# Entry to the last attention of a two-layer block: DMA order, queue of two loads, and order of the first score pairs

## The chip, the cores and the metric

The kernel is one program on one core of a Trainium2 chip. The metric is the device time in microseconds (us). A core has five engines that run side by side, each in its own program order: PE (TensorE, matmuls into PSUM), ACT (ScalarE), DVE (VectorE), POOL (GpSimd) and SP (SyncE, which here only issues DMAs). They wait for each other by semaphores. A DMA can be issued from SP's queue or from ACT's; in both cases the issuing engine first waits, in its own order, for what the DMA needs.

## The reference, cut to what matters

The whole model is a cross attention, a mixture of experts, a second cross attention, and then a self attention with a second mixture of experts. The change touches only the entry to that self attention (`L1_ffn`): 2 batches of 512 rows, width 128, 16 heads of 8.

```python
xn = layer_norm(x, g1, b1)
q = (xn @ Wq).reshape(B, S, H, dk).transpose(0, 2, 1, 3)
k = (xn @ Wk).reshape(B, S, H, dk).transpose(0, 2, 1, 3)
v = (xn @ Wv).reshape(B, S, H, dk).transpose(0, 2, 1, 3)
scores = jnp.einsum('bhqd,bhkd->bhqk', q, k) / np.sqrt(dk)
attn = jax.nn.softmax(scores, axis=-1)
o = jnp.einsum('bhqk,bhkd->bhqd', attn, v)
o = o.transpose(0, 2, 1, 3).reshape(B, S, D) @ Wo
x = x + o
```

## The kernel before

Every engine's program is written out by hand: a function such as `self_attention` exists once per engine and the calls in it are that engine's order. There is no scheduler. PSUM is six buffers in named rings: S0 and S1 (two banks each), T0, T1, C0, C1. The ring "W" is T0, T1, C1. `claim` on PE waits until the last reader of a buffer has freed it; `filled` on ACT or DVE waits until PE has filled it.

How the last attention is staged. Its queries and keys are split into three bf16 parts each (`qk[i][j]`, i = 0 queries, 1 keys; j = 0, 1, 2). Part 0 is a cast on ACT (`rounding(b, 0)`), the rest of the fp32 number is taken on DVE (`remainders`), part 1 is a cast of that (`rounding(b, 1)`, ACT), and part 2 comes from DVE (`third_parts`). SP then *parks* the parts in a DRAM scratch (`park`, L1716) and reads them back in another layout into `stackq` and `stackk` (`load_stacks`, L1728), 48 rows for each half of the partitions. In this layout one bf16 matmul with 48 rows gives fp32-like scores. `parked[i]` counts the landed DMAs of parking (three for the queries, four for the keys of a batch). `STACK_PARTS` cuts the loads: part 0 is batch 0, two columns of heads (4 DMAs of 96 KB, enough for unit 0), part 1 the other six columns (4 DMAs of 288 KB), parts 2 and 3 are batch 1.

A *unit* is one batch and four heads; there are 8. For each unit there are two passes:

- **Score pairs.** `score_pair` on PE (L719) computes the scores of 128 queries and two heads, two matmuls of 512 columns, into one S buffer; DVE (`pair_maxima`, L1490) takes the row maxima out of it. There are 8 pairs a unit, 64 in all, and only the two S buffers, so PE can be two pairs ahead of DVE.
- **The unit itself.** When all eight maxima of a unit are there, POOL splits them into two bf16 parts (`parts`, L1650 to L1652), PE turns them (`maxima`, L742), ACT copies them out (L1070), and four small DMAs put them as rows 48 and 49 of the stacks (`fill_maxima`, L1736; two DMAs for each of the two parts). Then PE computes the scores again, transposed and with the maximum subtracted by the two extra rows (L790), ACT takes the exponential (L1094), and PE multiplies with the values (L732). `PAIRS[u][kt]` says how many pairs of later units are put at two slots inside step kt of unit u.

The order at the entry. The last thing of the second cross attention is `value_rows(0)` (PE L702, ACT L897). PE then does four *warm* matmuls (`warm`, L320: matmuls of the identity whose result nobody reads), then ten score pairs with three warm matmuls behind each; behind the ninth pair it turns the maxima of unit 0 and transposes the normalised rows of batch 1 (`xt(3, 1)`, L330). Then come queries and keys of batch 1 (`queries_keys(1)`, L696), its value rows, two more pairs, and unit 0. DVE takes 5 maxima, normalises batch 1 (`normalise(3, 1)`, L1154), takes 5 more, does `remainders(1)` (L1196), 2 more, then the slots of unit 0 with `third_parts(1)` (L1206) behind the first slot. ACT does the maxima copy, `xt(3, 1)` (L854), `rounding(1, 0)` (L892), `value_rows(1)`, and then the exponentials of unit 0 with `rounding(1, 1)` behind the first four. Of batch 0, SP parks all parts of the queries ahead of all parts of the keys, loads part 0 and part 1, fills the maxima of unit 0, and then parks batch 1.

Of the kernel before, what the change touches and what calls it, by code (L numbers as in the profile page):

```python
# [36 lines left out]
P = 128  # L37
# [6 lines left out]
def build(nc, t, out):  # L44
    B, S, D = t["x"].shape
    _, T, C = t["ctx_768"].shape
    QT = S // P
    R = T - P
    STRIP = 32
    G4 = 4  # L50
# [4 lines left out]
    HS, DS = 16, 8  # L55
# [10 lines left out]
    with ctx:  # L66
# [83 lines left out]
        def hidden(n, b):  # L150

            if n == 0:
# [42 lines left out]
        TERMS = 6 * DS  # L195
# [53 lines left out]
        kpads_ready = sem("kpads_ready")  # L249
# [9 lines left out]

        block = ctx.enter_context(nc.Block())  # L260
        units = [(b, g) for b in range(B) for g in range(HS // G4)]
        PAIRS = [[(2, 1)] * QT] + [[(1, 1)] * QT] * 3 + [[(1, 1), (1, 1), (1, 0), (1, 0)], [(1, 1)] * QT,
                                                         [(1, 0), (1, 0), (0, 0), (0, 0)], [(0, 0)] * QT]
        PARKS = (3, 4)
        TERM_ROWS = (((0, slice(0, 3)), (1, slice(3, 5)), (2, slice(5, 6))),
# [16 lines left out]
        def taken(eng, key):  # L282

            eng.wait_ge(freed(key), at[key][1] + 1)

        def link(eng, name, ins):
# [2 lines left out]
            ins.then_inc(chain[name], 1)  # L289
            eng.wait_ge(chain[name], links[name])  # L290


        CHUNK = (0, P, 3 * P, 4 * P)
        PIECES = ((0, 0, 0, 0), (1, 0, 0, 64), (0, 1, 1, -32), (1, 1, 1, 32),
# [4 lines left out]
        def _(pe):  # L299
# [14 lines left out]
            def warm(ring, count):  # L314

                bank = RING[ring][uses[ring] % len(RING[ring])]
                if turns[bank]:
                    pe.wait_ge(FREE[bank], turns[bank])
                for _ in range(count):
                    mm(BANK[bank][:, 0:S].rearrange("p (q k) -> p q k", q=QT), identb[:, :],  # L320
                       identb[:, :].unsqueeze(1).broadcast_to([P, QT, P]), start=True, stop=True)
# [401 lines left out]
            def self_attention():  # L723
# [41 lines left out]
                                  start=True, stop=True)  # L765
                    last.then_inc(full(("sproj", b)), 1)

                warm("W", 4)
                for k in range(10):
                    score_pair()  # L770
                    warm("W", 3)
                    if k == 8:
                        maxima(0)
                        xt(3, 1, "W")
                        warm("W", 3)
                queries_keys(1)
                value_rows(1)
                for _ in range(2):
                    score_pair()
                    warm("W", 3)  # L780
                for u in range(len(uu)):
                    b, g = uu[u]
                    if g == 0:
# [60 lines left out]
        def _(act):  # L844
# [134 lines left out]
            def cross1():  # L979
                a = xa[1]  # L980
                exponentials(a, 1)
                for t in range(len(a.tiles)):
                    step(a, t)
                    if t == 2:
                        xt(2, 1)
                    if 3 <= t < 7 and t % 2:
                        query(a, 1, t - 3)
                    if t in (11, 12):
                        rounding(0, t - 11)
                value_rows(0)  # L990

            def gate(n, b):
# [70 lines left out]
            def self_attention():  # L1063
# [14 lines left out]
                    cp(OT[:, b, :], ps[:, :]).then_inc(freed(("onT", b)), 1)  # L1078

                maxima(0)  # L1080
                xt(3, 1)
                rounding(1, 0)
                value_rows(1)
# [46 lines left out]
        def _(dve):  # L1130
# [362 lines left out]
            def self_attention():  # L1493
# [15 lines left out]
                    taken(dve, ("sproj", b))  # L1509
                    statistics(4, b)  # L1510

                pair_maxima(5)
                normalise(3, 1)
                pair_maxima(5)
                remainders(1)
                pair_maxima(2)
                for u in range(len(uu)):
                    b, g = uu[u]
                    for kt in range(QT):
# [151 lines left out]
        def _(sp):  # L1671
# [36 lines left out]
            def park(b):  # L1708


                for i in range(2):
                    for j, to in TERM_ROWS[i]:
                        sp.wait_ge(rounded[i] if j < 2 else thirds[i], (2 * b + j if j < 2 else b) + 1)
                        dst = scratch[b, i, to].rearrange("r p s -> p r s")
                        src = qk[i][j].unsqueeze(1).broadcast_to([P, dst.shape[1], S])
                        sp.dma_start(dst, src).then_inc(parked[i], 16)  # L1716

            def load_stacks(k):
                b, cs = STACK_PARTS[k]
                for i in range(2):  # L1720
                    sp.wait_ge(parked[i], 16 * PARKS[i] * (b + 1))
                    if i == 1:
                        sp.wait_ge(kpads_ready, b + 1)
                    for par in range(2):
                        src = scratch[b, i].rearrange("r (d e c) s -> e (r d) c s", d=DS, e=2)[par]
                        rows_ = slice(64 * par, 64 * par + TERMS)
                        dst = (stackq, stackk)[i][b][rows_, cs, :]
                        sp.dma_start(dst, src[:, cs, :]).then_inc(stacked[k], 16)  # L1728

            def fill_maxima(u):  # L1730
                b, g = units[u]
                taken(sp, ("smT", u))
                for part in range(2):
                    for pair in range(2):
                        m0 = G4 * part + 2 * pair
                        sp.dma_start(stackq[b][48 + part:P:64, 2 * g + pair, :], mT[m0:m0 + 2, u % 2, :])\  # L1736
                            .then_inc(mrow_ready, 16)

            park(0)
            load_stacks(0)  # L1740
            load_stacks(1)
            fill_maxima(0)
            park(1)
            fill_maxima(1)
            load_stacks(2)
            fill_maxima(2)
            load_stacks(3)
            for u in range(3, len(units)):
                fill_maxima(u)
            for b in range(B):  # L1750
                taken(sp, ("dn", 1, b))
                sp.dma_start(out[b].rearrange("(q p) d -> p q d", p=P), x[:, b, :, :]).then_inc(stored, 16)
# [30 lines left out]
```

## Time and profile before

| | |
|---|---|
| median of 3 runs | 396.0 us (389.7, 396.0, 397.56) |
| the profiled execution | 394.43 us |
| its span, first to last instruction | 392.6 us |
| outside the span | 1.83 us |
| PE, DVE, ACT, POOL busy | 358.6, 275.0, 240.3, 52.4 us |
| mean granted PE clock of the span | 0.983 of full speed |
| chain that ended last | PE 66%, DVE 23%, ACT 7% |

The span is cut by time here, from the start of the span. The second cross attention ends at about 241.5 us; the score pairs begin at 243.2, unit 0 at 262.6, and the eight units last until 367. A busy share is a mean over stages with different limits, so the stretch from 229 to 287 us is read by itself: in the timelines of the engines (start, duration, engine, line, operation, count, and in brackets the idle time before it with what ended it), in the chain of work that ended last (start, duration, engine and what, line, count), and in windows of one microsecond with the granted clock. The count of a PE row in the timeline has fp32 matmuls twice, since they run as two passes.

### The profile page before, as it was taken

What the parts mean: (1) busy time and instruction counts of PE and PEld (TensorE: products, weight loads), DVE (VectorE), ACT (ScalarE), POOL (GpSimd) and SP (SyncE); (2) the same over time, 40 slices, a digit from 0 to 9 for tenths busy, and PEclk for the clock granted to TensorE, in tenths of its full rate; (3) what the DMA queues carried; (4) which work ended last, traced back from release to release, by engine and by line L of the source; (5) the groups of instructions that cost most, each with busy time, mean ns of one, the idle gap of its engine ahead of it and who ended that gap; (6) DMA issues with size and microseconds to landing.
All of it is one profiled execution on the core that took longest, in us unless ns stands there. A gap on an engine that the chain in (4) does not pass through costs nothing.

```text
span 392.6 us, 7626 instructions
## 1 busy us (share of the span) xinstructions
PE 358.6 (91%) x2742; PEld 226.7 (58%) x2742; DVE 275.0 (70%) x843; ACT 240.3 (61%) x698; POOL 52.4 (13%) x91
## 2 busy tenths in 40 slices
PE   7989999999999999997899998896889998898995
PEld 3456887778888766784676876231233333233554
DVE  2376988769989553982887885967898987932443
ACT  2257787777878558253485872045678887877330
POOL 3000471001100020020084202000000001010020
PEclk9999999999999999997899999996999999999999
DMA  7950000000000000000000027313330000000000
GB/s 181 284 115 1 2 2 1 3 0 3 2 3 1 2 0 2 0 3 0 3 1 2 0 69 200 56 41 123 80 83 3 2 3 2 2 3 2 0 28 27
DMA packets 15172, 13.03 MB, mean 33 GB/s; under 512 B 3040, under 2 KB 13503, under 8 KB 15135
## 3 DMA queue, kind: packets, MB, share of 16 engines
q1 hardware_dynamic: 14286, 11.51, 11.7%
q10 hardware_dynamic: 849, 1.04, 1.0%
q8 instruction: 22, 0.36, 0.4%
q14 instruction: 15, 0.12, 0.1%
HBM read 8.80 MB, written 3.67 MB: 32 GB/s over the span
## 4 chain that ended last, share of the span: by engine, by line
PE 66%; DVE 23%; ACT 7%; issue 3%; POOL 0%; ACTq 0%; POOLq 0%; DVEq 0%
PE pC L439 8%; PE pC L732 6%; DVE mx L1490 6%; PE pS L407 5%; PE pT L416 5%; ACT R L1094 4%; PE pT L392 3%; PE pS L542 3%; PE pS L379 3%; DVE prob L1240 3%; PE pS L719 2%; PE pT L790 2%; PE pT L366 2%; DVE prob L1219 2%; PE pC L449 2%
## 5 line engine op out<-in xcount | busy, mean ns | idle before, releaser
L1490 DVE TENSOR_REDUCE mx<-pS 128x2 f32<-128x1024 f32 x64 | 74.4, 1217 | 12.9 <-PE pS L719 12.7
L912 ACT ACTIVATE prob<-prob,nm 128x154 f32<-128x154 f32 x128 | 52.6, 414 | 4.6 <-DVE nm L1219 4.6
L1094 ACT ACTIVATE R<-pT 128x512 f32<-128x512 f32 x84 | 47.7, 605 | 11.8 <-PE pT L790 10.8
L439 PE MATMUL pC<-space,turned 128*128 128x128 f32 x384 | 50.8, 275 | 0.5 <-ACT prob L916 0.5
L439 PEld LDWEIGHTS pC<-space,turned 128*128 128x128 f32 x384 | 46.8, 192 | 1.6 <-issue 1.0
L925 ACT COPY turned<-pT 128x512 f32<-128x512 f32 x48 | 28.1, 586 | 24.5 <-PE pT L416 24.3
L1240 DVE TENSOR_TENSOR prob<-prob,rz 128x616 f32<-128x616 f32 x48 | 39.5, 823 | 1.6
L407 PE MATMUL pS<-space,R 64*128 64x154 f32 x384 | 38.2, 318 | 2.6 <-DVE R L1188 2.6
L732 PE MATMUL pC<-R,space 128*32 128x256 f32 x512 | 39.9, 397 | 0.0
L1219 DVE CUSTOM_DVE_ANT_0 prob<-pS,maskb 128x154 f32<-128x154 f32 x128 | 32.9, 313 | 8.5 <-PE pS L407 8.0
L407 PEld LDWEIGHTS pS<-space,R 64*128 64x128 f32 x384 | 27.7, 189 | 15.3 <-issue 11.0
L416 PE MATMUL pT<-ident,prob 128*128 128x128 f32 x192 | 31.3, 285 | 5.5 <-DVE prob L1240 4.0
L719 PE MATMUL pS<-space 48*128 48x512 bf16 x128 | 25.8, 395 | 7.6 <-DVE mx L1490 7.5
L916 ACT ACTIVATE prob<-pS,nm 128x154 f32<-128x154 f32 x64 | 24.1, 394 | 11.2 <-DVE nm L1229 11.2
L1094 ACT ACTIVATE R<-pC 128x512 f32<-128x512 f32 x44 | 26.7, 606 | 3.8 <-PE pC L790 3.3
L416 PEld LDWEIGHTS pT<-ident,prob 128*128 128x128 f32 x192 | 20.2, 140 | 14.4 <-DVE prob L1240 7.4
L790 PE MATMUL pT<-space 50*128 50x512 bf16 x84 | 26.1, 395 | 1.8 <-ACT R L1094 1.8
L912 ACT ACTIVATION_READ_ACCUMULATOR prob<-prob,nm 128x1 f32 x128 | 24.1, 188 | 0.0
L1580 POOL TENSOR_SCALAR ve<-mv 128x4 f32<-128x4 f32 x8 | 1.8, 227 | 159.0 <-DVE mv L1146 87.0
L719 PEld LDWEIGHTS pS<-space 48*128 48x128 bf16 x128 | 6.3, 94 | 28.1 <-DVE mx L1490 15.4
L732 PEld LDWEIGHTS pC<-R,space 128*32 128x32 f32 x512 | 11.2, 109 | 16.3 <-issue 13.8
L790 PE MATMUL pC<-space 50*128 50x512 bf16 x44 | 16.8, 383 | 2.3 <-ACT R L1094 2.3
(224 smaller groups left out, 609.2 us busy)
## 6 DMA issues: line engine op xcount, KB each, us to landing
parts_scratch<-space SPq DMA_DIRECT2D x6, 256.0 KB, 2.3
space<-parts_scratch SPq DMA_DIRECT2D x8, 192.0 KB, 3.7
space<-parts_scratch SPq DMA_DIRECT2D x4, 288.0 KB, 6.2
parts_scratch<-space SPq DMA_DIRECT2D x2, 384.0 KB, 3.0
parts_scratch<-space SPq DMA_DIRECT2D x6, 128.0 KB, 2.2
x<-in_x_dram SPq DMA_DIRECT2D x2, 256.0 KB, 6.7
space<-in_L_xattn_Wq_dram ACTq DMA_DIRECT2D x2, 256.0 KB, 7.6
space<-in_L_xattn_Wo_dram SPq DMA_DIRECT2D x1, 512.0 KB, 10.0
```

Of the source, the lines that this page charges most:

```text
L407: last = mm(ps[:, 512 * i + T * j:512 * i + T * (j + 1)], a.QT[b][r, c, q * P:(q + 1) * P], a.KT[r, c, b, :], start=True, stop=True, skip_ ...
L416: last = tr(ps[:, j * P:(j + 1) * P], prob[:, k % PSLOTS, CHUNK[j]:CHUNK[j] + P], ident[:, :])
L439: last = mm(ps[:, 0:D], turned[:, k % 3, j * P:(j + 1) * P], a.VO[:, b, g, j, :], start=(g == 0 and j == 0), stop=False, skip_group_check= ...
L719: last = mm(ps[:, 512 * i:512 * i + 512], stackq[b][r, c, q * P:(q + 1) * P], stackk[b][r, c, :], start=True, stop=True)
L732: last = mm(pv[STRIP * j:STRIP * (j + 1), w], VS[b][:, kt, G4 * g + j, :], PT[:, 4 * kt + j, w], start=(kt == 0 and half == 0), stop=(kt = ...
L790: mm(ps[:, :], stackk[b][r, c, kt * P:(kt + 1) * P], stackq[b][r, c, :], start=True, stop=True).then_inc(full(("sst", u, kt, j)), 1)
L912: last = A.activation(p, p, ACT.Exp, bias=nm[:, k % 4, j:j + 1], scale=-1.0, accum_out=z[:, k % 4, j:j + 1])
L925: cp(turned[:, k % 3, :], ps[:, :]).then_inc(freed(("pt", n, t)), 1)
L1094: A.activation(PT[:, 4 * kt + j, :], ps[:, :], ACT.Exp, scale=SSCALE)\
L1219: last = V.tensor_tensor_reduce(prob[:, t % PSLOTS, j * TP:j * TP + T], ps[:, c:c + T], maskb[:, q, :], -1.0, LARGEST, ALU.add, ALU.min, n ...
L1240: tt(o, o, rz[:, k % 4, :].unsqueeze(2).broadcast_to([P, G4, T]), ALU.mult).then_inc(p_ready, 1)
L1490: V.tensor_reduce(mx[:, u % 2, k // 2, j:j + 2], ps[:, :].rearrange("p (i k) -> p i k", i=2), AX.X, ALU.max).then_inc(freed(("ss", u, k)), 1)
```

## The change

1. `park` goes by parts: part 0 of queries and keys, then part 1 of both, then part 2 of both.
2. `load_stacks` and `fill_maxima` become helpers that take an engine. For batch 0, part 0, the key half (2 of 4 DMAs) is issued from ACT, ahead of ACT's `value_rows(0)`; the query half stays on SP. For unit 0, the second of the two parts of the maxima (2 of 4 DMAs) is issued from ACT, between the copy of the maxima and `xt(3, 1)`. All later loads and rows stay on SP, as before.
3. DVE takes eight maxima unbroken, then normalises batch 1, then 2, `remainders(1)`, 1.
4. PE loses the four warm matmuls ahead of the first pair, the three behind `xt(3, 1)` and the three behind the last pair that precedes unit 0 (and the three behind the twelfth). Its order is nine pairs, maxima of unit 0, `xt(3, 1)`, the tenth pair, `queries_keys(1)`, `value_rows(1)`, the eleventh pair, unit 0. The twelfth pair is inside unit 0: its first step has (2, 2) pairs instead of (2, 1).

```diff
-        PAIRS = [[(2, 1)] * QT] + [[(1, 1)] * QT] * 3 + ...
+        PAIRS = [[(2, 2)] + [(2, 1)] * (QT - 1)] + [[(1, 1)] * QT] * 3 + ...
+        def load_stacks(eng, k, sides):
+            b, cs = STACK_PARTS[k]
+            for i in sides:
+                eng.wait_ge(parked[i], 16 * PARKS[i] * (b + 1))
+                if i == 1:
+                    eng.wait_ge(kpads_ready, b + 1)
...
+                    eng.dma_start(dst, src[:, cs, :]).then_inc(stacked[k], 16)
+        def fill_maxima(eng, u, parts):
+            b, g = units[u]
+            taken(eng, ("smT", u))
+            for part in parts:
...
 # PE
-                warm("W", 4)
-                for k in range(10):
+                for k in range(9):
                     score_pair()
                     warm("W", 3)
-                    if k == 8:
-                        maxima(0)
-                        xt(3, 1, "W")
-                        warm("W", 3)
+                maxima(0)
+                xt(3, 1, "W")
+                score_pair()
+                warm("W", 3)
                 queries_keys(1)
                 value_rows(1)
-                for _ in range(2):
-                    score_pair()
-                    warm("W", 3)
+                score_pair()
 # ACT, cross1() and self_attention()
+                load_stacks(act, 0, (1,))
                 value_rows(0)
...
                 maxima(0)
+                fill_maxima(act, 0, (1,))
                 xt(3, 1)
 # DVE
-                pair_maxima(5)
+                pair_maxima(8)
                 normalise(3, 1)
-                pair_maxima(5)
+                pair_maxima(2)
                 remainders(1)
-                pair_maxima(2)
+                pair_maxima(1)
 # SP
-                for i in range(2):
-                    for j, to in TERM_ROWS[i]:
+                for part in range(3):
+                    for i, j, to in [(i, j, to) for i in range(2) for j, to in TERM_ROWS[i] if j == part]:
...
             park(0)
-            load_stacks(0)
-            load_stacks(1)
-            fill_maxima(0)
+            load_stacks(sp, 0, (0,))
+            load_stacks(sp, 1, (0, 1))
+            fill_maxima(sp, 0, (0,))
             park(1)
```

On PE, at the place between the ninth pair and unit 0 (L719 or, in the changed kernel, L740 are the two matmuls of a pair, L320 or L341 the warm ones, `mparts` the maxima of unit 0, `xh` the normalised rows of batch 1, `Wqk` its queries and keys), before:

```order
L719 MATMUL pS<-space 128x512 x2
L320 MATMUL pT<-identb 128x512 x3
L742 MATMUL pT<-identb,mparts 8x128 x4
L330 MATMUL pC<-ident,xh 128x128 x4
L320 MATMUL pT<-identb 128x512 x3
L719 MATMUL pS<-space 128x512 x2
L320 MATMUL pT<-identb 128x512 x3
L696 MATMUL pS<-xT,Wqk 128x512 x2
L702 MATMUL pT<-Ws,xT 128x128 x4
L719 MATMUL pS<-space 128x512 x2
L320 MATMUL pT<-identb 128x512 x3
```

and now:

```order
L740 MATMUL pS<-space 128x512 x2
L341 MATMUL pT<-identb 128x512 x3
L763 MATMUL pT<-identb,mparts 8x128 x4
L351 MATMUL pC<-ident,xh 128x128 x4
L740 MATMUL pS<-space 128x512 x2
L341 MATMUL pT<-identb 128x512 x3
L717 MATMUL pS<-xT,Wqk 128x512 x2
L723 MATMUL pT<-Ws,xT 128x128 x4
L740 MATMUL pS<-space 128x512 x2
L808 MATMUL pT<-space 128x512 x2
L740 MATMUL pS<-space 128x512 x4
```

Three warm matmuls have gone from ahead of the tenth pair, and unit 0 (L808, two of its score matmuls) stands right behind the eleventh pair.

On DVE, at the same place (L1490 or L1510 are maxima of pairs, `xh` the normalisation of batch 1, the two rows of `space` the remainders and the third parts of batch 1), before:

```order
L1490 TENSOR_REDUCE mx<-pS 128x2 x5
L1154 TENSOR_SCALAR xh<-x,mv,r 128x128 x4
L1490 TENSOR_REDUCE mx<-pS 128x2 x5
L1196 TENSOR_TENSOR space<-pS,space 128x512 x2
L1490 TENSOR_REDUCE mx<-pS 128x2 x4
L1206 TENSOR_TENSOR space<-space 128x512 x2
```

and now:

```order
L1510 TENSOR_REDUCE mx<-pS 128x2 x8
L1174 TENSOR_SCALAR xh<-x,mv,r 128x128 x4
L1510 TENSOR_REDUCE mx<-pS 128x2 x2
L1216 TENSOR_TENSOR space<-pS,space 128x512 x2
L1510 TENSOR_REDUCE mx<-pS 128x2 x3
L1226 TENSOR_TENSOR space<-space 128x512 x2
```

The normalisation has moved behind the last maximum of unit 0; the third parts stand behind 13 maxima instead of 14.

On ACT, at the end of the second cross attention and the entry (L943 the last copies of the cross attention, `parts_scratch` the key half of the first load, `Wk` the maxima rows), now:

```order
L943 COPY turned<-pT 128x512 x2
L303 DMA space<-parts_scratch 48x1024 x2
L915 COPY space<-pT 128x64x8
L1089 COPY Wk<-pT 8x512
L311 DMA space<-Wk 2x512 x2
L872 ACTIVATE xT<-pC,cols 128x512
L910 CAST space<-pS 128x512 x2
```

Before, the same rows stood there without the two DMA rows.

## Rows read from the trace of the kernel before

**Rows 1.** The page: busy time, share of the span, instructions of PE.

```profile
PE 358.6 (91%) x2742; PEld 226.7 (58%) x2742; DVE 275.0 (70%) x843; ACT 240.3 (61%) x698; POOL 52.4 (13%) x91
```

**Rows 2.** Timeline of SP's queue (start, duration of issuing, line, what).

```profile
235.93 0.33 SPq L1716 DMA_DIRECT2D parts_scratch<-space  x1
...
237.83 0.51 SPq L1716 DMA_DIRECT2D parts_scratch<-space  x1
...
240.16 0.77 SPq L1728 DMA_DIRECT2D space<-parts_scratch  x2
...
240.97 0.89 SPq L1728 DMA_DIRECT2D space<-parts_scratch  x2
```

**Rows 3.** Landing time after issue of the four rows of rows 2, in order.

```profile
DMA to landing us min/median/max: 1.7/1.7/1.7
...
DMA to landing us min/median/max: 2.3/2.3/2.3
...
DMA to landing us min/median/max: 2.1/2.2/2.3
...
DMA to landing us min/median/max: 4.2/4.9/5.5
```

**Rows 4.** Chain that ended last, 243 to 287 us (start, duration, what).

```profile
243.60 5.75 DVE mx L1490 x5
249.35 1.02 DVE xh L1154 x4
250.38 3.40 DVE mx L1490 x3
...
254.72 0.39 PE pT L742 x4
...
257.41 1.73 PE pS L696 x4
...
268.27 0.60 PE pS L719
...
269.30 1.86 PE pC L732 x16
...
273.12 1.24 DVE mx L1490
...
285.60 1.00 PE pC L732 x16
```

**Rows 5.** Timeline of PE around its idle times (in brackets).

```profile
181.28 1.75 PE L392 MATMUL pS<-xT,space 128*128 128x512 f32 x2 [2.17 <-ACT prob L916]
...
242.20 1.04 PE L320 MATMUL pT<-identb 128*128 128x512 bf16 x4 [0.68 <-ACT space L897]
...
357.89 0.39 PE L790 MATMUL pC<-space 50*128 50x512 bf16 x1 [1.07 <-ACT R L1094]
```

**Rows 6.** Windows of PE: stretch, its length, busy, granted clock, DMA.

```profile
182.00:183.00 1.00, 1.00 (x3) 0.50 0.00 0
...
267.00:268.00 1.00, 0.00 (x0) 0.50 0.94 300
...
274.00:275.00 1.00, 0.60 (x10) 1.00 0.01 4
```

**Rows 7.** Timeline of ACT at the maxima rows of unit 0.

```profile
255.14 0.57 ACT L1070 COPY Wk<-pT 8x512 bf16<-8x512 bf16 x1 [13.00 <-PE pT L742]
255.73 0.78 ACT L854 ACTIVATE xT<-pC,cols 128x512 f32<-128x512 f32 x1
```

**Rows 8.** Timeline of ACT's DMA issues at the kernel's start.

```profile
1.23 0.75 ACTq L1109 DMA_DIRECT2D turned<-in_ctx_dram  x1
2.01 0.36 ACTq L1111 DMA_DIRECT2D Wk<-in_L_xattn_Wkv_dram  x1
```

**Rows 9.** Timeline of DVE from the remainders of batch 1 on.

```profile
259.85 1.29 DVE L1196 TENSOR_TENSOR space<-pS,space 128x512 f32<-128x512 f32 x2 [1.93 <-ACT space L892]
261.06 4.61 DVE L1490 TENSOR_REDUCE mx<-pS 128x2 f32<-128x1024 f32 x4
265.78 1.29 DVE L1206 TENSOR_TENSOR space<-space 128x512 bf16<-128x512 f32 x2
267.00 3.48 DVE L1490 TENSOR_REDUCE mx<-pS 128x2 f32<-128x1024 f32 x3
```

More of the change, by code:

```diff
@@ L261, in build @@
         units = [(b, g) for b in range(B) for g in range(HS // G4)]
-        PAIRS = [[(2, 1)] * QT] + [[(1, 1)] * QT] * 3 + [[(1, 1), (1, 1), (1, 0), (1, 0)], [(1, 1)] * QT,
+        PAIRS = [[(2, 2)] + [(2, 1)] * (QT - 1)] + [[(1, 1)] * QT] * 3 + [[(1, 1), (1, 1), (1, 0), (1, 0)], [(1, 1)] * QT,
                                                          [(1, 0), (1, 0), (0, 0), (0, 0)], [(0, 0)] * QT]
@@ L290, in link @@
             eng.wait_ge(chain[name], links[name])
+        def load_stacks(eng, k, sides):
[4 more added lines that the diff above has]
+                    eng.wait_ge(kpads_ready, b + 1)
+                for par in range(2):
+                    src = scratch[b, i].rearrange("r (d e c) s -> e (r d) c s", d=DS, e=2)[par]
+                    rows_ = slice(64 * par, 64 * par + TERMS)
+                    dst = (stackq, stackk)[i][b][rows_, cs, :]
+                    eng.dma_start(dst, src[:, cs, :]).then_inc(stacked[k], 16)
[3 more added lines that the diff above has]
+            for part in parts:
+                for pair in range(2):
+                    m0 = G4 * part + 2 * pair
+                    eng.dma_start(stackq[b][48 + part:P:64, 2 * g + pair, :], mT[m0:m0 + 2, u % 2, :])\
+                        .then_inc(mrow_ready, 16)
         CHUNK = (0, P, 3 * P, 4 * P)
@@ L1716, in park @@
                         sp.dma_start(dst, src).then_inc(parked[i], 16)
[L1718 to L1737, printed above, removed]
             park(0)
-            load_stacks(0)
-            load_stacks(1)
-            fill_maxima(0)
+            load_stacks(sp, 0, (0,))
+            load_stacks(sp, 1, (0, 1))
+            fill_maxima(sp, 0, (0,))
             park(1)
[L1744 to L1747, printed above, removed]
+            fill_maxima(sp, 1, (0, 1))
+            load_stacks(sp, 2, (0, 1))
+            fill_maxima(sp, 2, (0, 1))
+            load_stacks(sp, 3, (0, 1))
             for u in range(3, len(units)):
-                fill_maxima(u)
+                fill_maxima(sp, u, (0, 1))
             for b in range(B):
```

## The prediction

> **What bounds the kernel now.** I read the page first: PE is busy 91% of the span, DVE 70%, ACT 61% [rows 1]. Over the whole span that says PE, but the change touches a stretch of 30 us, so I went to the chain of work that ended last from 243 to 287 us [rows 4]. There the chain begins with five maxima on DVE (243.60, 5.75), goes on with the normalisation of batch 1 (249.35, 1.02), and back to three maxima (250.38, 3.40). That is DVE without a gap: a maximum takes about 1.15 us (four in 4.61 [rows 9]), and PE with a pair and three warm matmuls keeps pace. The 1.02 us of normalisation stand between the fifth and the sixth maximum, while unit 0 can't have its maximum rows before the eighth. Behind the eighth the chain leaves DVE, goes over POOL to PE's transposes (254.72) and ACT's copy, and reaches queries and keys of batch 1 at 257.41 [rows 4]. From there it runs over ACT's roundings and DVE's remainders, maxima and third parts to the 17th pair at 268.27.
>
> The second view is DVE from the remainders on: remainders at 259.85, four maxima to 265.67, the third parts, three more maxima ending at 270.48 [rows 9]. The fourth is PE's own idle times and the granted clock in windows of one microsecond. At 267 to 268 us the clock is at 0.50, so 1.2 GHz in place of 2.4, and it is back at 274 [rows 6]. The same 16 value matmuls take 1.86 us in it and 1.00 after it [rows 4]. Ahead of 268.27 PE had stood idle while DVE did the third parts. At 181.28 it had been idle for 2.17 us and the window behind it shows 0.50 too; an idle time of 1.07 us at 357.89 did nothing of the kind [rows 5, 6].
>
> **The change, part by part.** I follow the chain: S is the start of the first maximum (243.60 now), Q the start of queries and keys (257.41 now, so Q = S + 13.8), and P the start of the 17th pair (268.27, so P = Q + 10.86).
>
> *Parking and the first loads (S).* Now the last part of the keys is parked at 237.83 and lands 2.3 us later; at once two key loads of 96 KB go at 240.16, landing 2.1 and 2.3 later, so the last is there at about 242.9 [rows 2, 3]. With parts parked as they are made, only the third parts come last: those of the queries were issued at 235.93, those of the keys are ready one DVE operation later (1.29 for two, so 0.65 [rows 9]), at 236.6. With 2.3 us to land, ACT can issue at 238.9, where its last copies of the cross attention are about done. Two issues, at 0.36 to 0.75 us each [rows 8], taken as 0.5: the second goes at 239.4. Alone it lands at 239.4 + 2.3 = 241.7. It is not alone: SP, which no longer waits for the keys, issues the query half of part 0 at 237.6 and then the query half of part 1, two transfers of 288 KB, at about 238.5 and 238.9, ahead of ACT's. Now these stand behind the key loads, at 240.97, and land 4.2 and 5.5 us after issue, 1.9 more for the first than a 96 KB one for 192 KB more [rows 2, 3]. If the two queues share evenly, as many bytes of the big ones go with the 192 KB of the keys, which costs up to 1.9: 243.6. If both big ones go first: 238.9 + 5.5 + 1.9 = 246.3 at the outside. I take the middle of alone and evenly shared, 242.65. PE is free for a pair from 241.52 (242.20 less 0.68 idle [rows 5]), for the four warm matmuls that stood there are gone; the first maximum starts some 0.4 us behind the landing. S = 243.05, a gain of 0.55; ends 242.1 (gain 1.5) and 246.7 (loss 3.1). The query parking gains nothing: it was first already.
>
> The Trainium skill ("DMA: Bandwidth & Descriptors", section "Issuing engines are not separate DMA queues") says that DMAs of different issuers run on the same 16 engines and interleave, and that a second issuer saves only issuing time. By it the split itself is worth the two issues of 0.4 us, S = 242.4 if nothing collided, and its word on interleaving speaks for the collision above; no row here yet shows two queues at once.
>
> *Eight maxima unbroken (S to Q).* The eighth now ends at S + 9.15 (5.75 + 3.40 [rows 4]), 1.02 sooner. To PE's transposes it is 0.94 (254.72 less 253.78), they take 0.39, and ACT's copy is done at S + 11.1 [rows 4, 7]. The normalisation lies beside that: it ends at S + 10.2 and PE's transposes of it at S + 11.1. But ACT now issues two DMAs ahead of `xt(3, 1)`: 1.0 (0.7 to 1.5 [rows 8]). Behind them come the 0.78 of `xt` [rows 7], and queries and keys start at S + 12.9, against 13.8. PE's tenth pair and its warm matmuls lie beside ACT's issues, where before they stood between `xt` and the queries: 256.51 to 257.41, the 0.9 that this step gains. Ends: 0.4 and 1.2.
>
> *Queries to the 17th pair (Q to P).* On DVE stand, before and now, the remainders, five maxima and the third parts ahead of what frees PE's buffer for that pair; only the place of the third parts moves from behind the fourth to behind the third maximum. They need ACT's second rounding, which stands behind four exponentials, and two of these wait for PE to come past the twelfth pair: Q + 5.3, exponentials to Q + 6.7, rounding of the queries to Q + 7.25; DVE comes to it at Q + 7.2. No wait to speak of, gain 0, loss to 0.5.
>
> *Unit 0 earlier.* Its first scores stand at about Q + 3 instead of Q + 5.2, so some 3.7 us earlier in all, and the maxima rows have been issued by then (S + 12.1, over 4 us earlier than needed). But scores 3 and 4 of its second step stand behind the 16th and 17th pair in both programs, and these hang on DVE. Costed at 0. The cover is DVE's maxima; were they faster, it would count.
>
> *Later loads.* Parking batch 1 starts 1 to 2 us earlier; its stacks are not needed before unit 2. 0.
>
> Sum: 0.55 + 0.9 = 1.45, and from P on the order is the same but for the twelfth pair, so it carries to the end: 394.43 - 1.45 = 393.0 against the profiled execution. The median of the runs is 396.0, 1.6 above it, from three runs that span 7.9; I add half of that, 0.8: **393.8 us**.
>
> **Rivals.**
> - *The clock stays up at unit 0.* It pays if DVE's waits no longer leave PE idle for 2.2 us in one piece. The third parts now fall between pairs that PE had issued ahead: I count about 1.7 idle, one pair, 0.8 idle. That lies between the 1.07 that did nothing and the 2.17 that halved the clock [rows 5]. If it stays up, the 4.85 us from 268.27 to 273.12 shrink at the ratio of the value matmuls, 1.86 to 1.00 [rows 4], and then DVE, done with its maxima at 270.48 instead of waiting to 273.12 [rows 9], gets its next pair some 2.0 us earlier. 393.8 - 2.0 = 391.8. Against it: two idle times close together leave PE as little busy as one.
> - *Nothing gained.* The big query loads take as much as the earlier parking gives, S = 244.0, a loss of 0.4; ACT's issues take 0.75 each and leave 0.4 of the step to Q. 395.2.
> - *Slower: the clock falls at the first pair.* PE has no warm matmuls from 241.52 to the landing. If the loads land behind 243.7, PE has been idle for the 2.17 us [rows 5] behind which the clock was halved. Then it is at half speed for about 6.9 us (267.1 to 274.0 [rows 6]) just where PE feeds DVE: a pair and three warm matmuls, now near 1.1, take about 2.05, longer than the 1.15 of a maximum. In 6.9 us go 3.4 pairs instead of 6.0, a loss of 2.6 × 1.15 = 3.0. With S later by about 1.2 and the 0.9 gained: 395.2 + 1.2 + 3.0 - 0.9 = 398.5. The point that decides is a landing at 243.7, just behind my evenly shared case.
>
> The Trainium skill ("TensorE: Matmul & The Clock Gate", section "Part 1: The HAM clock gate") calls the slow clock the default that activity lifts. By that rule taking warm matmuls away is a risk, not a saving, and the last rival is its case.
>
> **How the numbers follow.** Forecast 0.45, clock up 0.20, nothing gained 0.18, slower 0.17. The forecast's own range is 392.3 to 394.8. The range over the cases, with the scatter of the runs, is 390.0 to 398.3. A measurement of this kernel tells about 2%, 7.9 us, from no change: faster by more than that is 0.05 (clock up and a lucky set of runs), slower 0.04, within 0.91.
>
> **What would show it.** In the changed profile: the last key load issued on ACT's queue near 239.4 and landed near 242.6; the first maximum near 243.05, eight in a row, ending near 252.2; queries and keys 12.9 behind the first maximum; ACT's two issues ahead of `xt`, near 0.5 each; unit 0's first scores near 259, but the 17th pair not before 266.8; the clock at 0.50 somewhere behind 265. Wrong would make it: key loads landing behind 243.7 with the clock at 0.50 in the first pairs; an ACT stall ahead of its last issue that delays `value_rows(0)`; or the part behind the 17th pair not keeping its length.

## The result, and the profile after

The changed kernel takes 398.01 us (median of 4 runs, 394.52 to 399.7) beside 394.84 us before (median of 4), a ratio of 1.0118 with a 95% interval of 1.0066 to 1.0169: slower by 1.2%, where I had forecast 1.45 us faster. Two later comparisons, 12 runs of the changed kernel each, give 1.0017 (0.9976 to 1.0059) and 1.0031 (0.9991 to 1.0071). The ratios, here and below, leave out executions that lie far above a kernel's fastest, so they aren't the quotient of the two medians (1.008 in the first comparison). The three ratios weighted by their intervals give 1.0047 (1.0021 to 1.0072), though the first alone lies well above the other two; the plain means over all executions, 396.3 us for the changed kernel (28) and 394.3 for before (109 of the later comparisons, one at 500 us left out), differ by 2.0. I read that as about 2 us slower, 0.5%.

Its profiled execution is one of the quick ones, 394.52 us with a span of 392.6, the same as before. That is no evidence of "no change": the two spans are equal because clock dips elsewhere differ. I call E the end of the last value rows of the cross attention (L702, now L723). It is at 241.53 before and 238.87 after, though the work of PE, ACT and DVE ahead of it is the same; what has changed there is the order of parking and the issue of the loads, and a dip of the clock that starts near 182 us lasts 6.8 us before and 3.4 after.

PE at the entry after the change (timeline):

```profile
237.81 1.06 PE L723 MATMUL pT<-Ws,xT 128*128 128x128 f32 x8
241.81 0.39 PE L740 MATMUL pS<-space 48*128 48x512 bf16 x2 [2.94 <-DMA space<-parts_scratch]
...
259.26 0.39 PE L808 MATMUL pT<-space 50*128 50x512 bf16 x2 [0.53 <-ACT space L915]
...
265.52 0.61 PE L740 MATMUL pS<-space 48*128 48x512 bf16 x2 [1.94 <-DVE mx L1510]
266.65 0.61 PE L740 MATMUL pS<-space 48*128 48x512 bf16 x2 [0.52 <-DVE mx L1510]
```

The first pair answers to 243.17 before, where PE had been idle for 0.68 us and then did four warm matmuls [rows 5]. Now it is idle for 2.94 us, waiting for the loads. The chain of the changed kernel over the entry:

```profile
235.62 0.32 ACTq L303
235.94 0.03 issue
235.97 5.79 DMA space<-parts_scratch
241.76 0.05 issue
241.81 0.41 PE pS L740 x2
242.22 0.02 issue
242.24 9.15 DVE mx L1510 x8
...
252.75 0.58 ACT Wk L1089
253.34 0.02 issue
253.36 0.59 ACTq L311
253.95 0.03 issue
253.99 0.49 ACTq L311
254.48 0.05 issue
254.53 0.79 ACT xT L872
255.31 0.25 issue
255.56 1.97 PE pS L717 x4
```

Three things stand in it that were not on the chain before [rows 4]: the key load that ACT issued, 5.79 us from issue to landing; and ACT's two issues of maxima rows, 0.59 and 0.49. The normalisation is off the chain, as meant: eight maxima in one piece, 9.15. With S the start of the first maximum, Q that of queries and keys of batch 1, P that of the 17th pair, from the profiles (before, after):

| step | before | predicted | after |
|---|---|---|---|
| E to S | 2.07 | 1.5 | 3.37 |
| S to Q | 13.65 | 12.9 | 13.32 |
| Q to P | 11.02 | 10.9 | 11.09 |
| E to P | 26.74 | 25.3 | 27.78 |
| P to first output transposes of unit 0 | 16.7 | 16.7 | 16.7 |

So the change costs 1.04 us at the entry in an execution whose clock stays up there (27.78 less 26.74). What follows P is alike in order. The dip in unit 0 is there in both, 6.8 us long, and begins 25 to 26 us behind E in both: before at 267 [rows 6], after at 264. Windows of PE after the change (stretch, its length, busy share and instructions, granted clock, DMA share and GB/s):

```profile
263.00:264.00 1.00, 0.58 (x4) 1.00 0.13 43
264.00:265.00 1.00, 0.00 (x0) 0.75 1.04 342
265.00:266.00 1.00, 0.48 (x2) 0.50 1.02 340
```

### The profile page after: what moved, and what is told of

It reads as the page before. It is cut to its first block, busy times and chain, and to the rows that moved or that the text cites. A ratio compares the mean times of both kernels' runs of the same rounds, so it can differ in the third digit from the quotient of the medians.

```text
span 392.6 us, 7600 instructions
## 1 busy us (share of the span) xinstructions
PE 354.4 (90%) x2729; PEld 225.6 (57%) x2729; DVE 274.9 (70%) x843; ACT 240.4 (61%) x698; POOL 52.5 (13%) x91
## 3 DMA queue, kind: packets, MB, share of 16 engines
q10 hardware_dynamic: 985, 1.24, 1.3%
## 4 chain that ended last, share of the span: by engine, by line
PE 65%; DVE 23%; ACT 6%; issue 3%; DMA 1%; ACTq 0%; POOL 0%; POOLq 0%; DVEq 0%
PE pC L460 7%; DVE mx L1510 7%; PE pC L753 7%; PE pS L428 6%; PE pT L437 5%; PE pT L413 3%; PE pS L563 3%; ACT R L1114 3%; PE pS L400 3%; DVE prob L1260 3%; PE pS L740 2%; PE pS L635 2%; PE pT L808 2%; PE pT L387 2%; DVE prob L1239 2%
## 5 line engine op out<-in xcount | busy, mean ns | idle before, releaser
L1510 DVE TENSOR_REDUCE mx<-pS 128x2 f32<-128x1024 f32 x64 | 74.3, 1215 | 12.5 <-PE pS L740 12.2
L943 ACT COPY turned<-pT 128x512 f32<-128x512 f32 x48 | 28.2, 587 | 24.4 <-PE pT L437 24.3
L740 PE MATMUL pS<-space 48*128 48x512 bf16 x128 | 25.7, 395 | 11.2 <-DVE mx L1510 8.3
L808 PE MATMUL pT<-space 50*128 50x512 bf16 x84 | 25.9, 390 | 2.4 <-ACT R L1114 1.8
L740 PEld LDWEIGHTS pS<-space 48*128 48x128 bf16 x128 | 6.3, 94 | 30.9 <-DVE mx L1510 16.0
L808 PE MATMUL pC<-space 50*128 50x512 bf16 x44 | 16.8, 383 | 2.3 <-ACT R L1114 2.3
```

The source lines that it names most:

```text
L740: last = mm(ps[:, 512 * i:512 * i + 512], stackq[b][r, c, q * P:(q + 1) * P], stackk[b][r, c, :], start=True, stop=True)
L808: mm(ps[:, :], stackk[b][r, c, kt * P:(kt + 1) * P], stackq[b][r, c, :], start=True, stop=True).then_inc(full(("sst", u, kt, j)), 1)
L943: cp(turned[:, k % 3, :], ps[:, :]).then_inc(freed(("pt", n, t)), 1)
L1510: V.tensor_reduce(mx[:, u % 2, k // 2, j:j + 2], ps[:, :].rearrange("p (i k) -> p i k", i=2), AX.X, ALU.max).then_inc(freed(("ss", u, k)), 1)
```

## The experiments

The theories. *Collision*: SP's big loads, which it now issues at the same time as ACT issues the keys, hold the key loads back. (Transfer theory in the texts below.) *Clock*: PE's new idle times, with fewer warm matmuls beside them, lower its clock. *Elsewhere*: the order on PE and DVE costs. Times below are from each kernel's own profile, with E as origin.

**e1, the changed kernel again.** No edit.

> The changed kernel once more, for its spread. Clock theory (PE's idle time ahead of the first pair, 2.94 us in the profile, makes the clock fall in most executions just where PE feeds DVE): 3 to 5 us slower than the kernel before in most executions, with a mean granted clock near 0.96, and as fast as before in the few where it stays up (0.98). Transfer theory (only the later landing of the key loads costs): about 1.0 us slower in every execution, with the clock as before. Elsewhere theory (the warm matmuls taken away further on and the later pairs cost it): slower by 3 to 5 us, the half clock behind 252 us.

Ratio 1.0017 (0.9976 to 1.0059), mean granted clock over its runs 0.973, over those of before 0.980. Its profile has the first pair at E + 2.92 like the other, and then the clock at half speed from 244.6 to 248.0: S to Q took 14.61 instead of 13.32. The clock theory had the dip right in kind. That it comes in most executions and costs 3 to 5 us was wrong.

**e2, first loads on one queue.**

```diff
-                load_stacks(act, 0, (1,))
-            load_stacks(sp, 0, (0,))
+            load_stacks(sp, 0, (0, 1))
```

> The changed kernel with all four first loads on SP's queue, the query half first, and the big loads behind them. From the end of the cross attention's value rows (called E) the last key load should land near E + 0.2 to 0.6 and not E + 2.9. Clock theory: first maximum near E + 0.8, clock as before, 1.5 us faster than the kernel before. Transfer theory: the same in the profile, but the change of the median against the changed kernel is only about 2.5 us. Elsewhere theory: still 2 us or more slower than before, with the clock down behind 252 us.

All four loads of part 0 landed by E (issued from 239.40 on, E = 243.28), the first pair began at once, S = E + 0.38. SP's timeline has the eight loads in one piece; its DMA summary gives the 96 KB ones (size, median from issue to landing):

```profile
239.40 3.57 SPq L303 DMA_DIRECT2D space<-parts_scratch  x8
```

```profile
space<-parts_scratch SPq DMA_DIRECT2D x4, 96.0 KB, 2.5
```

E to P is 25.18, 2.6 shorter than changed and 1.56 shorter than before. The ratio is 0.9983 (0.9943 to 1.0023): most of that doesn't show in the runs. Their mean clock is 0.975. The maxima rows are still split here, and S to Q is 13.71.

**e3, ten warm matmuls while PE waits.**

```diff
+                warm("W", 10)
                 for k in range(9):
```

> The changed kernel, both queues as they are, with ten warm matmuls ahead of the first pair, so that PE is idle for less than 1 us while it waits for the loads. The landing stays at E + 2.9 and the first maximum at about E + 3.4. Clock theory: the clock doesn't fall there, about 1 us slower than before, so some 3 us faster than the changed kernel. Transfer theory: no change to the changed kernel. Elsewhere theory: no change to the changed kernel, the clock down behind 252 us.

1.0010 (0.9957 to 1.0063), from very scattered runs (391.5 to 400.9). In the profile E to P (27.78) is that of the changed kernel and the clock is up at the entry. The last key load landed at E + 2.45, and the first pair came at E + 2.94, right behind the ten warm matmuls:

```profile
239.39 2.33 PE pT L341 x10
```

The mean clock of the 12 executions, 0.975, is that of the changed kernel (0.973 and 0.977). No gain that can be measured: the clock theory is not borne out for this place as the main loss.

**e4, the order on PE and DVE alone.** Parking by queries and keys, all DMAs on SP and `warm("W", 4)` at the entry as before.

> Only the order on PE and DVE is changed (eight maxima unbroken, tenth to twelfth pair, fewer warm matmuls behind the ninth pair); parking, the queues of loads and maxima rows and the four warm matmuls of the entry are as before. First maximum at E + 2.07. Clock and transfer theories: 1 to 2 us faster than before (the normalisation off the chain 1.0, ACT without its two issues 1.0 more). Elsewhere theory: 2 us or more slower than before.

0.9939 (0.9894 to 0.9984), faster than before. S = E + 2.07 as before, S to Q 12.13, E to P 25.30: 1.44 shorter. *Elsewhere* is out for the entry: the order gains what I had predicted of it, and more, without ACT's issues. Its mean clock is lower than that of before on the same chip, though, 0.976 against 0.980. Its chain:

```profile
245.56 9.15 DVE mx L1509 x8
...
256.04 0.59 PE pC L351 x4
256.62 0.32 PE pS L740 x2
256.95 0.75 PE pT L341 x3
257.70 1.96 PE pS L717 x4
```

There the way to queries and keys is PE's own work, behind no wait for ACT.

**e5, all DMAs on SP**, parking by parts, new order, no warm matmuls at the entry.

```diff
-                load_stacks(act, 0, (1,))
-                fill_maxima(act, 0, (1,))
-            load_stacks(sp, 0, (0,))
+            load_stacks(sp, 0, (0, 1))
-            fill_maxima(sp, 0, (0,))
+            fill_maxima(sp, 0, (0, 1))
```

> The changed kernel with both queue splits taken back: the four first loads and the four maxima rows are all issued by SP; parking by parts, the order on PE and DVE and the missing warm matmuls stay. If the collision of the loads (1.3 us against before, 2.9 against one queue) and ACT's two issues (1.2 us) are what the change lost, then from the end of value rows (E): first maximum at E + 0.4, queries and keys 12.1 behind it, 17th pair near E + 23.6 against 26.74 before and 27.78 changed, and the runs near 3 us faster than before. If the missing warm matmuls cost more than the queues, it stays within 1 us of before.

S = E + 0.36 came as expected. S to Q is 12.51 where I had expected 12.1, and E to P 23.96, which is 2.8 shorter than before. The 0.4 is in the maxima: the warm matmuls behind the first pair wait for ACT's copy of the value rows, so the second pair comes late, and the chain has

```profile
241.97 8.02 DVE mx L1508 x7
```

which ends 9.52 behind S (S = 240.47), not 9.15. The runs did not come as expected: 0.9974 (0.993 to 1.0018), in two heaps, eight from 390.2 to 394.0, with a mean 1.9 us below that of before, and four at 396.8 to 397.1. The four have the lowest mean clock, 0.965, and none of them was profiled: that more time at half clock gives the gain back in them is inferred.

**e6, the same with warm matmuls where PE waits in unit 0.**

```diff
-                                for _ in range(PAIRS[u][kt][0]):
+                                for i_ in range(PAIRS[u][kt][0]):
+                                    if u == 0 and kt < 2:
+                                        warm("W", (2, 2, 6, 2)[2 * kt + i_])
                                     score_pair()
```

> The kernel of the run before with warm matmuls put where PE waits for maxima in unit 0: two ahead of each pair of the first slot of step 0, six and two in step 1. If PE's idle time there (1.9 us in one piece, 0.5 to 0.7 beside it) is what halves the clock behind 260 us, the dip is gone, and from the 17th pair to the first output transposes of unit 0 it takes 14.7 us instead of 16.7. If the dip comes from elsewhere it stays, and the time is that of the run before.

0.9897 (0.9851 to 0.9944), six runs from 388.66 to 392.18, mean clock 0.9915. The dip in unit 0 is gone, and P to the first output transposes is 15.1 instead of 16.7 (expected 14.7). E to P is 24.75, 0.8 longer than in e5: in this execution the last key load took 3.4 us to land instead of 2.4, with all loads in SP's queue and the big ones behind it, so the first pair came at E + 0.82; and the warm matmuls in unit 0 make Q to P 11.36 instead of 11.09. PE's timeline where the dip had been, and the windows of the same stretch:

```profile
260.70 1.47 PE L341 MATMUL pT<-identb 128*128 128x512 bf16 x6
262.97 0.39 PE L740 MATMUL pS<-space 48*128 48x512 bf16 x2 [0.80 <-DVE mx L1510]
```

```profile
261.00:262.00 1.00, 1.00 (x6) 1.00 0.70 230
262.00:263.00 1.00, 0.20 (x3) 1.00 1.04 342
```

**e7, big loads held back.** The changed kernel with one wait on SP.

```diff
             load_stacks(sp, 0, (0,))
+            sp.wait_ge(stacked[0], 16 * 4)
             load_stacks(sp, 1, (0, 1))
```

> The changed kernel, the key half of the first load still on ACT's queue, but SP holds the four big loads back until the first load has landed. Collision theory: the key loads land 2.3 to 2.6 us after issue instead of 5.8, near E - 0.4, and the first pair starts at E, not at E + 2.9. If ACT's queue itself is slow, they still land more than 4 us after issue.

ACT's key loads in this kernel, by its DMA summary:

```profile
space<-parts_scratch ACTq DMA_DIRECT2D x2, 96.0 KB, 2.6
```

and the same two in the changed kernel:

```profile
space<-parts_scratch ACTq DMA_DIRECT2D x2, 96.0 KB, 4.8
```

One by one they land 2.5 and 2.7 us behind their issue here, and 3.8 and 5.8 in the changed kernel.

With nothing of the big loads in flight, the first pair starts at E - 0.07. The collision is shown, and ACT's queue is as quick as SP's. What the changed kernel's trace says of the order is finer than "ahead": the keys were issued at E - 3.25 and E - 2.90, SP's big loads at E - 3.06, E - 2.59, E - 2.05 and E - 1.66. Only one big load stood ahead of the second key load and none ahead of the first, and both were late. On one queue, with the first big load 0.47 behind the last key load (e5), the keys took 2.4. Whether it is the second queue or the smaller distance in time that hurts, no run separates.

**e8, maxima rows on ACT alone.** The kernel of e4 with `fill_maxima` split as in the change.

> The kernel in which only the order on PE and DVE was changed, plus the split of unit 0's maxima rows: two of the four DMAs on ACT ahead of the transposed rows' copy. If ACT's issues stand on the chain, queries and keys start 13.3 us behind the first maximum instead of 12.1; if they are hidden, 12.1.

S to Q is 13.45 where e4 has 12.13: 1.3 us, all of it ACT's issues on the chain. The same profile has a long dip. PE waited twice for DVE (timeline), and its clock went down at 265 and came back at 285.5 (windows):

```profile
263.33 0.39 PE L740 MATMUL pS<-space 48*128 48x512 bf16 x2 [0.74 <-DVE mx L1510]
...
265.59 0.60 PE L740 MATMUL pS<-space 48*128 48x512 bf16 x2 [0.74 <-DVE mx L1510]
```

```profile
265.00:266.00 1.00, 0.41 (x4) 0.51 0.00 0
...
284.00:285.00 1.00, 1.00 (x10) 0.50 0.00 0
285.00:286.00 1.00, 1.00 (x8) 0.75 0.00 0
```

P to the first output transposes took 20.4 instead of 16.7, in e7's profile too (half speed from 260 to 280). The chain shows where: from one of the maxima on it to the next, a step of unit 0 took 6.00 us (274.11 to 280.11), nearly all of it PE's matmuls at half clock but for the 1.24 of the maximum:

```profile
274.11 1.24 DVE mx L1510
...
276.00 1.01 PE pC L753 x8
...
280.11 1.24 DVE mx L1510
```

In the kernel before, whose dip had ended at 273.8, the same step took 4.04, from 273.12 [rows 4] to 277.16:

```profile
277.16 1.24 DVE mx L1490
278.44 0.39 PE pS L719 x2
278.83 0.57 PE pC L732 x8
```

**e9, the changed kernel with the warm matmuls of e6.**

> The changed kernel with both queue splits kept, and only the warm matmuls at the waits of unit 0 added (2, 2, 6, 2, as in the run that had them). Clock theory (what spoils the runs is the dip of the clock inside unit 0, which the removed warm matmuls let start early and sometimes last 20 us): dip gone, the 17th pair at E + 27.8 to 28.1 as in the changed kernel, 15.1 from there to the first output transposes, about 0.5 to 1 us faster than before. Queue theory (the collision and ACT's issues are all of the loss): still slower than before by 1 us.

0.9979 (0.9944 to 1.0014), mean clock 0.9875. E to P 27.71, dip gone, P to the transposes 15.1. Both theories hold a part in the profile: the entry is as slow as it was, and 1.6 us come back by the clock behind P. The runs can't be told from those of before, where the clock theory had 0.5 to 1 us faster and the queue theory 1 us slower.

**e10, the kernel before with warm matmuls in unit 0.** The edit of e6 with (0, 1, 1, 8).

> The kernel before with warm matmuls at the waits of unit 0, one, one and eight where its idle times are. If the dip behind 266 us comes from the 2.15 us of idle time there, it is gone and the kernel is about 1.6 us faster, 15.1 from the 17th pair to the first output transposes. If the dip stays, no change.

0.9941 (0.9904 to 0.9978). E to P 26.75 as before, P to the transposes 15.1, clock 1.00 throughout its profile. The cause of the dip in the kernel before is shown too: fill the idle time, and it is gone. One profile would prove little, since the dip near 181 us is missing from it as well, with nothing changed there. But the mean clock of the 12 executions is 0.991 against 0.982, and of all profiles here the four with warm matmuls at the waits of unit 0 (e6, e9, e10, e14) have no dip in that stretch, and the thirteen without them all have one.

```profile
262.66 1.90 PE L320 MATMUL pT<-identb 128*128 128x512 bf16 x8
264.89 0.39 PE L719 MATMUL pS<-space 48*128 48x512 bf16 x2 [0.33 <-DVE mx L1492]
```

**e11, parking by parts alone.**

```diff
-                for i in range(2):
-                    for j, to in TERM_ROWS[i]:
+                for part in range(3):
+                    for i, j, to in [(i, j, to) for i in range(2) for j, to in TERM_ROWS[i] if j == part]:
```

> The kernel before with parking by parts alone. The key loads should be issued about 1 us earlier and land by E, but the four warm matmuls of the entry, which wait for ACT's copy, still end at E + 1.7: first maximum at E + 2.07 as before, no gain. If the landing and not the warm matmuls set the first pair before, it is at about E + 1.3.

S = E + 2.08: nothing gained. The four warm matmuls, behind ACT's copy, set the first pair in the kernel before, not the loads:

```profile
242.57 1.04 PE L320 MATMUL pT<-identb 128*128 128x512 bf16 x4 [0.68 <-ACT space L897]
243.54 0.39 PE L719 MATMUL pS<-space 48*128 48x512 bf16 x2
```

**e12, the twelfth pair back.** e5 with the pair ahead of unit 0 and its warm matmuls.

```diff
-PAIRS = [[(2, 2)] + [(2, 1)] * (QT - 1)] + ...
+PAIRS = [[(2, 1)] * QT] + ...
-                score_pair()
+                for _ in range(2):
+                    score_pair()
+                    warm("W", 3)
-                pair_maxima(1)
+                pair_maxima(2)
```

> All DMAs on SP, parking by parts, eight maxima unbroken, no warm matmuls at the entry, but the twelfth pair back ahead of unit 0 with three warm matmuls behind the eleventh and the twelfth, as before. First maximum at E + 0.4, 17th pair near E + 24.0, the same as with the pair inside unit 0. If starting unit 0 early with PE half idle is what makes the clock fall early and stay down (mean clock 0.972 over its runs, 20.5 us at half speed in two profiles), the mean clock is back at 0.98 and the long dips are gone; median near 3 us below before. If not, mean clock stays near 0.972.

0.9956 (0.992 to 0.9991), but the medians of all executions, 393.40 and 393.42, don't differ, where I had expected 3 us. E to P is 23.96, as in e5: where the pair stands costs nothing in itself up to P. Mean clock 0.976 against e5's 0.972, from different chips: the long stay at half clock is not undone by this. The dip in this profile lasts 10.2 us as e5's does, but it begins at 266.6 and ends 9.7 behind P (e5's 5.7 behind), and P to the transposes took 18.2 instead of 16.7.

**e13, the changed kernel on another chip.**

> The changed kernel on a further chip, beside the kernel before. If the changed kernel is really 1.2% slower (4.7 us, as first measured from four executions of each), the ratio is near 1.012; if the profiles tell the whole (1.0 us more at the entry in an undisturbed execution, up to 2.4 where the clock falls there, and now and then a long dip in unit 0), it is between 1.002 and 1.006, with a mean clock near 0.973 against 0.981.

1.0031 (0.9991 to 1.0071), mean clock 0.977 against 0.981 (the execution at 500 us left out). Of the explanations the second: the 1.2% is not reproduced. This profile caught the fall at the entry again:

```profile
242.09 0.39 PE L740 MATMUL pS<-space 48*128 48x512 bf16 x2 [2.94 <-DMA space<-parts_scratch]
242.41 0.82 PE L341 MATMUL pT<-identb 128*128 128x512 bf16 x3
243.16 0.61 PE L740 MATMUL pS<-space 48*128 48x512 bf16 x2
243.70 1.46 PE L341 MATMUL pT<-identb 128*128 128x512 bf16 x3
245.09 0.61 PE L740 MATMUL pS<-space 48*128 48x512 bf16 x2
```

The pairs come 1.93 us apart (243.16 to 245.09) instead of 1.07, longer than a maximum, so DVE waits: S to Q 14.65, E to P 29.11.

**e14, the kernel of e6 on the chip of e13.**

> The best version so far (all DMAs on SP, warm matmuls at the waits of unit 0) on a further chip; so far six executions. If its gain is the 2.0 us at the entry and the 1.6 us of the dip, the ratio is near 0.990, mean clock near 0.99.

0.9887 (0.9848 to 0.9925), mean clock 0.987, E to P 24.22, no dip in unit 0. It stands: the version with all DMAs on SP and warm matmuls at the waits is 1.1% faster than the kernel before, and beats the changed one.

**e15, all warm matmuls back but those of the entry.** e12 with `warm("W", 3)` behind `xt(3, 1, "W")`.

> The kernel with the twelfth pair back ahead of unit 0, plus the three warm matmuls behind the transposed rows of batch 1, so that of the removed warm matmuls only the four of the entry are missing. Queries and keys 13.1 behind the first maximum (0.6 later than without), 17th pair near E + 24.6. If the missing warm matmuls ahead of unit 0 are what lowers the mean clock, it is back at 0.981; if the order itself (unbroken maxima) does it, it stays near 0.975.

S to Q 12.99 and E to P 24.37, near the 13.1 and 24.6 expected. Mean clock 0.978, between the two values that were to be told apart; ratio 0.9968 (0.9928 to 1.0009). Inconclusive.

## Why the prediction was wrong

The sum was 0.55 for the first loads plus 0.9 for the unbroken maxima. Measured from E to P it is a loss of 1.30, a gain of 0.33 and a loss of 0.07. The step that failed is the price of the collision of the loads; the second step was mis-sized, and what follows P was wrongly taken to carry over.

**Parking and first loads.** The times of issue were right or better: query loads at E - 3.9 (predicted E - 3.9), key loads at E - 3.25 and E - 2.9 (predicted E - 2.6 and E - 2.1). The term that failed is the landing, "I take the middle of alone and evenly shared": 1.0 us was allowed for the collision, and it took 3.1 (5.8 against 2.7 for the same load in e7). The landing lies between my evenly shared case and both big loads first. The keys were even issued 0.7 earlier than I had put them, and the big loads where I had put them, so fewer bytes stood ahead of the keys than I had counted. The Trainium skill ("DMA: Bandwidth & Descriptors", section "Issuing engines are not separate DMA queues") says that DMAs of different issuers run on the same 16 engines and interleave. The runs agree: 2.5 and 2.7 us alone, 3.8 and 5.8 beside the big loads. A gain of 0.55 predicted, a loss of 1.3 measured. The step had a gain to make that I undervalued too: with one queue, without the four warm matmuls and with parking by parts, S falls by 1.7 (e2, e5). Parking by parts alone gains nothing, since the warm matmuls set S before (e11).

**Eight maxima unbroken.** Right in mechanism. The way to Q was to gain 0.9 and gained 0.33, since ACT's issues with the waits around them took 1.2 rather than 1.0, another 0.25 passed ahead of the queries, and the base was 13.65, not 13.8 (I read Q from the chain, which counts it from the end of the work ahead; by PE's timeline it is 257.25). I had seen ACT's issues as a cost inside a gain; e4 and e8 show that the gain without them is 1.5, so the split throws 1.2 to 1.3 us away to spare SP two issues nobody waits for.

**Queries to the 17th pair, unit 0 earlier, later loads.** Right, 11.09 and no gain from the earlier unit 0 (0.7 us earlier, not 3.7).

**From P on.** "From P on the order is the same but for the twelfth pair, so it carries to the end" is the sentence that made the gain of any entry doubtful. Same order isn't same clock. Of 28 executions of the changed kernel 17 have a mean clock of 0.974 or less, of 109 of before 20. I had bounded the dip by one kind of idle time, 2.2 us in one piece. In e8 the clock fell at 265.0 with nothing longer than 0.74 in the 3 us ahead of it. The same waits don't always do it: the changed kernel's own profile has 0.53, 0.74 and 0.74 too, and its clock stayed up until 264.5, inside the wait of 1.94. The dip in unit 0 lasts 3.4, 6.8, 10.2 or 20.5 us from one profile to the next. Read over all profiles, what it costs goes by how long behind P it ends: with no dip P to the transposes takes 15.1, ending 3.4 to 3.6 behind P 16.1, ending 4.6 to 5.7 behind 16.6 to 16.7, ending 9.7 behind 18.2 (e12), ending 16.2 behind 20.4 (e7, e8).

**The rival with the clock up at unit 0** failed at its idle times: I had counted 1.7 and 0.8, they were 1.94 and 0.52, and the clock fell inside the first.

**The slower rival** named the right place and mechanism. Its point of decision was passed (PE idle for 2.94), but the clock fell in two of four profiles with such a wait (e1, e13; not in the changed kernel's own, nor in e9, where the wait is 2.60) and for 3.4 us, not 6.9: a price of 1.3, not 3.0. That its 398.5 lies beside the first median of 398.01 is luck, for the later comparisons don't repeat that median. Together: about 1.0 where the clock stays up at the entry (E to P 27.78, and 27.71 in e9), 1.3 more in perhaps half, and longer dips in unit 0 now and then, which is of the size of the 2 us between the means. That is a sum from four profiles, not a measured split.

**Not of the change.** A dip around 181 us lasts 0 to 10.2 us from one execution to the next and moves E between 238.1 and 243.5. One around 385 (in e11 and e14 one near 328) comes or not and moves the end by 1.6. These scatter more than the change's whole effect.

**Open.** Why the clock in unit 0 sometimes stays at half for 20.5 us, and how much of the lower mean clock of the new order belongs to the missing warm matmuls ahead of unit 0 (e12 and e15 move it by less than the scatter between chips). That long dips make up the longer times is seen in single profiles (e7, e8) and for the rest inferred from mean clocks. Why the first comparison gave 1.2% and the later ones 0.2 and 0.3% was not found; four executions of each are few beside this scatter. Untested is the obvious repair of the split: keys on ACT's queue, with SP's big loads held back by half a microsecond only.

## What to carry to other kernels

A transfer that something waits for should not have larger ones issued beside it from another queue at the same time: here the second queue saved 0.3 us of issuing (against e2) and cost 3.1 in flight. An issue placed on a busy engine's chain is paid in full. Where PE waits for another engine in pieces of 0.5 to 2 us close together, put matmuls nobody reads into the waits: here that alone gained 0.6% on the kernel before, and with it the savings of the entry showed in the runs too (e14). When executions differ by dips elsewhere, compare stretches from a common event of the profiles, not spans.

## What I had not expected of the hardware

- Two key loads of 96 KB took 3.8 and 5.8 us from issue to landing with loads of 288 KB issued between and behind them on the other queue, and 2.5 and 2.7 without. The first was late though every large load was issued behind it.
- A PE idle time of 2.94 us left the clock up in one execution; in two others, with 2.92 and 2.94, the clock fell 0.1 and 1.0 us after the first pair had begun. The idle time does not decide it alone. The Trainium skill ("TensorE: Matmul & The Clock Gate", section "Part 1: The HAM clock gate") has activity lift the clock, and e6 and e10 agree: with matmuls without a reader at the waits, 1.47 and 1.90 us of them in the longest, the dip was gone.
- Dips had lengths near 3.4, 6.8, 10.2 and 20.5 us. Of 20.5 us at half clock the kernel lost 3.7 more than of 6.8, for it then reached into steps that take 6.0 us at half clock and 4.0 at full.
